# First layer of a four-turn kernel: value buffers, order of TensorE's products, denominators, router norm, and filler products at the turn's end

## The edit

Values get four SBUF buffers in place of two. TensorE makes them as halves of 512 tokens, placed one at a time between the spreads, with the first values in PSUM banks 0 and 1 and those of chunks 1 and 2 in banks 6 and 7. The running sums of the denominators are no longer made by a series of adds on VectorE: TensorE accumulates one product with the triangular matrix and seven with a matrix of ones. The scale of the routers' norm is worked out from the variance that the layer norm before has left, and GpSimd, not VectorE, multiplies by it. The products for the three k matrices start on each half of the transposed rows as it is ready. The second spread of chunk 0 lands in other banks, and its third one no longer waits for the move of the second. At the end of each turn TensorE makes 14 further products that nothing reads.

```diff
@@ -49,7 +49,12 @@
 LATE = 3
+VALS = 4
+HALVES_BEFORE = (0, 1, 1, 1, 1, 1, 0, 0)
+HALVES_AFTER = (0, 0, 0, 1, 1, 0, 0, 0)
+V_MOVED = {1: 4, 3: 5, 4: 6, 5: 7}
 KD = 5
+KEEP_AWAKE = 14
 DEPTH = 2
@@ -154,7 +159,6 @@
         ex = take([T, 48])
-        rsum = take([T, H0])
         alpha = take([T, H0])
@@ -164,7 +168,7 @@
         AB3T = take([N], BF16)
-        vsb = take([2, N])
+        vsb = take([VALS, N])
         sm = take([2, N])
@@ -198,7 +202,7 @@
         qkf, qkr = [v[:].rearrange("p (q t) w -> p q (t w)", q=2) for v in (xf, tmp2)]
-        qk3 = take([2, 3, N], BF16, route_end)
+        qk3 = take([2, 3, N], BF16, 12288)
         on = tmp[:].rearrange("p t w -> p (t w)")
@@ -284,6 +288,10 @@
         up_at = {v: i for i, v in enumerate(up_ring)}
+
+        def value_bank(c):
+
+            return 6 if c in (1, 2) else 0
@@ -496,6 +504,8 @@
             with nc.Fori(0, B, engines=(pool.engine,), hint_back_edge=True, head_slot={pool.engine: 0}) as b:
+                pool.wait_ge(S["rn"], 1)
+                pool.tensor_tensor(xr0[:], xn[:], bc(nr_y[:], [P, T, W], 2), ALU.mult).then_inc(S["xr"], T)
                 for c in range(CH):
@@ -506,7 +516,7 @@
                         pool.wait_ge(S["o"], c - 1)
-                    pool.tensor_tensor(ub[:, c % 2], vsb[:, c % 2], bsb[:, c % 2], ALU.mult).then_inc(S["ub"], 1)
+                    pool.tensor_tensor(ub[:, c % 2], vsb[:, c % VALS], bsb[:, c % 2], ALU.mult).then_inc(S["ub"], 1)
                 pool.wait_ge(S["s"], T)
@@ -601,31 +611,36 @@
                     act.wait_ge(S["v_ps"], c + 1)
-                    if c >= 2:
-                        act.wait_ge(S["cv"], c - 1)
-                        act.wait_ge(S["ub"], c - 1)
-                    act.copy(vsb[:, c % 2], pair(0)).then_inc(S["vsb"], 1)
-
-                for i in range(2):
-                    act.wait_ge(S["xrT_ps"], 4 * i + 4)
-                    act.activation(xr0T[:, i * HALF:i * HALF + HALF], PS[:, 6 + i, :], ACT.Identity,
-                                   scale=res["norm_w"][:, 0:1]).then_inc(S["xrT"], 1)
-                act.wait_ge(S["c3T_ps"], 1)
-                act.copy(cross3T[0:PCS * H0], PS[0:PCS * H0, 2:4, :].rearrange("p a n -> p (a n)")).then_inc(S["c3T"], 1)
-                move_v(0)
-                act.wait_ge(S["ab3T_ps"], 1)
-                act.copy(AB3T, pair(4)).then_inc(S["ab3T"], 1)
-                act.wait_ge(S["bx_ps"], 1)
-                act.copy(bsb[:, 0], pair(6)).then_inc(S["bsb"], 1)
-                move_v(1)
-                move_v(2)
-                for c in range(1, CH):
+                    if c >= VALS:
+                        act.wait_ge(S["cv"], c - VALS + 1)
+                        act.wait_ge(S["ub"], c - VALS + 1)
+                    act.copy(vsb[:, c % VALS], pair(value_bank(c))).then_inc(S["vsb"], 1)
+
+                def move_b(c):
+
                     act.wait_ge(S["bx_ps"], c + 1)
...
                         act.wait_ge(S["ub"], c - 1)
-                    act.copy(bsb[:, c % 2], pair(4)).then_inc(S["bsb"], 1)
-                    if c + 2 < CH:
-                        move_v(c + 2)
+                    act.copy(bsb[:, c % 2], pair(4 if c else 0)).then_inc(S["bsb"], 1)
+
+                move_v(0)
+                act.wait_ge(S["c3T_ps"], 1)
+                act.copy(cross3T[0:PCS * H0], PS[0:PCS * H0, 2:4, :].rearrange("p a n -> p (a n)")).then_inc(S["c3T"], 1)
+                for i in range(2):
+                    act.wait_ge(S["xrT_ps"], 4 * i + 4)
+                    act.activation(xr0T[:, i * HALF:i * HALF + HALF], PS[:, i, :], ACT.Identity,
+                                   scale=res["norm_w"][:, 0:1]).then_inc(S["xrT"], 1)
+                move_v(1)
+                act.wait_ge(S["ab3T_ps"], 1)
+                act.copy(AB3T, pair(4)).then_inc(S["ab3T"], 1)
+                move_b(0)
+                move_v(2)
+                move_b(1)
+                move_v(3)
+                for c in range(1, CH - 1):
+                    if c in V_MOVED:
+                        move_v(V_MOVED[c])
+                    move_b(c + 1)
                 act.wait_ge(S["rt_in"], 1)
@@ -1006,8 +1021,13 @@
                 dve.wait_ge(xn_tiles, b * T + T)
-                rms_scales(xn, xr0, range(T))
-                rms_apply(xn, xr0, range(T))
+                link(dve.tensor_tensor(nr_t[:], nr_y[:], nr_y[:], ALU.mult))
+                link(dve.tensor_tensor(nr_t[:], nr_t[:], mv[:, :, 1], ALU.mult))
+                link(dve.tensor_scalar(var[:], nr_t[:], 1e-6, None, ALU.add))
+                rsqrt(var[:], nr_y[:], nr_t[:], 2)
+                link(dve.scalar_tensor_tensor(nr_t[:], nr_y[:], -0.5, nr_y[:], ALU.mult, ALU.mult))
+                link(dve.tensor_tensor(nr_t[:], nr_t[:], var[:], ALU.mult))
+                dve.scalar_tensor_tensor(nr_y[:], nr_t[:], 1.5, nr_y[:], ALU.add, ALU.mult).then_inc(S["rn"], 1)
                 dve.wait_ge(S["lg"], 1)
@@ -1021,12 +1041,6 @@
                 dve.tensor_tensor(cross3[:, :, 2], rem, cross3[:, :, 1], ALU.subtract).then_inc(S["c3"], 1)
-                link(dve.memset(rsum[:, 0], 0.0))
-                for t in range(T - 1):
-                    ins = dve.tensor_tensor(rsum[:, t + 1], rsum[:, t], cross[:, t], ALU.add)
-                    if t < T - 2:
-                        link(ins)
-                ins.then_inc(S["rs"], 1)
                 dve.wait_ge(S0["act0"], 3)
@@ -1044,7 +1058,7 @@
                     dve.wait_ge(S["vsb"], c + 1)
-                    dve.tensor_tensor(pair(2), vsb[:, c % 2], pair(2), ALU.mult).then_inc(S["cv"], 1)
+                    dve.tensor_tensor(pair(2), vsb[:, c % VALS], pair(2), ALU.mult).then_inc(S["cv"], 1)
                     dve.wait_ge(S["cv"], c + 1)
@@ -1448,19 +1462,22 @@
                 transposes(xn, 6, None, "xnT_ps")
-                pe.wait_ge(S["xnT"], 2)
                 for t in range(T):
+                    if t % 4 == 0:
+                        pe.wait_ge(S["xnT"], t // 4 + 1)
                     ins = mm(PS[:, 4, 48 * t:48 * t + 48], xT[:, P * t:P * t + P], res["k123"][:])
                 ins.then_inc(S["lg"], 1)
-                transposes(xr0, 6, "xr", "xrT_ps")
-
-                def values(c):
-
-                    if c:
+
+                def value_half(i):
+
+                    c, hf = i // 2, i % 2
+                    if c == 2 or c >= 4:
                         pe.wait_ge(S["vsb"], c)
-                    for hf in range(2):
-                        ins = mm(PS[:, hf, :], res["vw"][:, P * c:P * c + P], xT[:, HALF * hf:HALF * hf + HALF])
-                    ins.then_inc(S["v_ps"], 1)
+                    elif c == 3:
+                        pe.wait_ge(S["bsb"], 1)
+                    ins = mm(PS[:, value_bank(c) + hf, :], res["vw"][:, P * c:P * c + P], xT[:, HALF * hf:HALF * hf + HALF])
+                    if hf:
+                        ins.then_inc(S["v_ps"], 1)
@@ -1470,56 +1487,79 @@
                 pe.wait_ge(S0["b_loaded"], 16 * len(LOAD_B))
-                values(0)
+                value_half(0)
+                value_half(1)
+                pe.wait_ge(S["ex"], 1)
+                den = PS[:, 5, 0:T * H0].rearrange("p (t h) -> p t h", h=H0)
+                mm(den, upper[:], ex[:, :, 0:16], stop=False)
+                for t in range(1, T):
+                    ins = mm(den[:, t:T], ones[:], ex[:, 0:T - t, 0:16], start=False, stop=(t == T - 1))
+                ins.then_inc(S["den_ps"], 1)
                 pe.wait_ge(S0["casts"], 4)
...
                 ins.then_inc(S["c3T_ps"], 1)
-                pe.wait_ge(S["rs"], 1)
-                mm(PS[:, 5, 0:T * H0], upper[:], ex[:, :, 0:16], stop=False)
-                mm(PS[:, 5, 0:T * H0], ones[:], rsum, start=False).then_inc(S["den_ps"], 1)
+                pe.wait_ge(S["vsb"], 1)
+                transposes(xr0, 0, "xr", "xrT_ps")
+                value_half(2)
                 pe.wait_ge(S["c3T"], 1)
                 spread(2, 0, cross3T, 0, "x_ps")
-                values(1)
+                value_half(3)
                 pe.wait_ge(S["ab3"], 1)
...
                 ins.then_inc(S["ab3T_ps"], 1)
+                value_half(4)
                 pe.wait_ge(S["ab3T"], 1)
                 pe.wait_ge(S["xrT"], 2)
-                spread(6, 64, AB3T, 0, "bx_ps")
+                spread(0, 64, AB3T, 0, "bx_ps")
+                spread(4, 0, AB3T, 0, "ax_ps")
+                value_half(5)
...
                     pe.wait_ge(S["o"], c + 1)
+                    if c == 0:
+                        pe.wait_ge(S["vsb"], 3)
                     for t in range(T):
...
-                for c in range(CH):
-                    if c:
-                        pe.wait_ge(S["bsb"], c + 1)
-                    spread(4, 0, AB3T, c, "ax_ps")
-                    if c + 2 < CH:
-                        values(c + 2)
+                pe.wait_ge(S["sm"], 1)
+                spread(2, 0, cross3T, 1, "x_ps")
+                value_half(6)
+                pe.wait_ge(S["t1"], 1)
```

(35 more changed lines are left out.)

## The program it belongs to

```python
# first layer, 16 heads, 64 values a head
p1 = sum(sin(a1 * n + b1) * c);  p2 = sum(sin(a2 * n + b2) * c)
cross = x @ k1.T + p1; diag = x @ k2.T; extra = x @ k3.T
values = einsum('bnw,hwa->bhna', x, value_weight)
cross, diag, extra = exp(clip(...)), exp(clip(...)), exp(clip(...))
num = cumsum(cross * values, axis=2) * p2e * extra + values * diag
den = cumsum(cross, axis=2) * p2e * extra + diag
out = num / den
s = einsum('bhna,hwa->bnw', out, output_weight)
# experts' input, ahead of the router's products
xr = x * rsqrt(mean(x * x) + 1e-6) * norm_w
...
```

## Baseline

| what | value |
|---|---|
| time, median of 3 | 2421.49 us |
| profiled execution | 2423.03 us, span 2420.6 us |
| TensorE matmul busy | 2075.5 us (86%) |
| TensorE weight load busy | 1205.1 us (50%) |
| VectorE busy | 1903.5 us (79%) |
| ScalarE busy | 1446.4 us (60%) |
| GpSimd busy | 602.4 us (25%) |
| mean granted TensorE clock | 0.938 of full speed |
| chain that ended last, by engine | PE 54%, DVE 22%, ACT 16%, issue 5% |

### One profiled run, no edit

How to read it: one execution, slowest core, us unless ns; L and a number is a source line. 1 busy time by engine, 2 the same in 40 slices (tenths; PEclk the granted TensorE clock), 3 DMA queues, 4 the chain that set the end, 5 groups by cost and what they waited for, 6 DMA issues and landing times.

```text
span 2420.6 us, 49362 instructions
## 1 busy us (share of the span) xinstructions
PE 2075.5 (86%) x18320; PEld 1205.1 (50%) x18320; DVE 1903.5 (79%) x3743; ACT 1446.4 (60%) x3066; POOL 602.4 (25%) x480
## 2 busy tenths in 40 slices
PE   5997899787799699978879969988788996998876
PEld 4675233556467423364647733336464772334745
DVE  7746898988765699888785579988887458998786
ACT  4334698748334379784733438967563344996664
POOL 2622000432252200134134310031505330004050
PEclk9998799999899789999989979999998996999999
DMA  4001200100000210011000031010100003001010
GB/s 159 1 1 48 60 12 7 35 21 20 19 1 1 77 33 9 19 24 32 16 10 1 1 86 27 9 30 12 33 14 9 1 1 93 20 12 34 5 34 22
DMA packets 63896, 63.28 MB, mean 26 GB/s; under 512 B 22000, under 2 KB 49200, under 8 KB 63152
## 3 DMA queue, kind: packets, MB, share of 16 engines
q1 hardware_dynamic: 60472, 57.27, 9.4%
q10 hardware_dynamic: 3192, 2.90, 0.4%
HBM read 24.68 MB, written 15.01 MB: 16 GB/s over the span
## 4 chain that ended last, share of the span: by engine, by line
PE 54%; DVE 22%; ACT 16%; issue 5%; DMA 2%; SPq 1%; POOL 0%; DVEq 0%; ACTq 0%; POOLq 0%
PE PS L1427 51%; ACT arena L775 9%; DVE arena L1160 3%; DVE arena L1270 2%; ACT arena L717 2%; DVE s_at L1245 1%; DVE arena L1238 1%; PE PS L1445 1%; DMA tmp<-xf 1%; DVE tmp L1245 1%; ACT arena L742 1%; ACT arena L783 1%; DVE arena L1368 1%; ACT x_in L789 1%; DVE mv L882 1%
## 5 line engine op out<-in xcount | busy, mean ns | idle before, releaser
L1427 PE MATMUL PS<-arena 128*32 128x256 f32 (+5 forms) x11328 | 787.2, 326 | 114.0 <-DVE arena L1160 26.0
L1427 PEld LDWEIGHTS PS<-arena 128*32 128x32 f32 (+5 forms) x11328 | 347.0, 118 | 553.3 <-ACT arena L717 203.1
L1160 DVE TENSOR_REDUCE arena<-PS 128x2 f32<-128x1024 f32 x512 | 592.6, 1216 | 30.5 <-PE PS L1427 29.2
L717 ACT ACTIVATE arena<-PS 128x512 f32<-128x512 f32 x944 | 513.3, 596 | 94.2 <-PE PS L1427 70.8
L670 ACT ACTIVATE arena<-PS 128x512 f32<-128x512 f32 x256 | 150.8, 598 | 245.5 <-PE PS L1427 245.4
L1427 PEld LDWEIGHTS PS<-w2e,arena 128*128 128x128 f32 x2048 | 246.0, 192 | 49.7 <-issue 49.7
L1123 DVE TENSOR_TENSOR arena<-PS,arena 128x512 f32<-128x512 f32 x128 | 86.4, 689 | 214.9 <-PE PS L1427 214.5
L1427 PE MATMUL PS<-w2e,arena 128*128 128x128 f32 x2048 | 247.4, 275 | 0.0
L775 ACT ACTIVATE arena<-PS,arena 128x128 f32<-128x128 f32 x512 | 234.0, 584 | 0.0
L520 POOL TENSOR_TENSOR zz<-zz,arena 128x512 f32<-128x512 f32 x104 | 135.4, 1302 | 271.5 <-DVE arena L1123 243.0
L1427 PE MATMUL PS<-wqkv,arena 128*128 128x512 f32 x384 | 180.1, 607 | 21.7 <-ACT arena L757 21.7
(11 more groups left out here) (309 smaller groups left out, 3298.2 us busy)
## 6 DMA issues: line engine op xcount, KB each, us to landing
arena<-arena SPq DMA_DIRECT2D x120, 128.0 KB, 2.3
scr_q<-arena SPq DMA_DIRECT2D x40, 128.0 KB, 2.4
scr_k<-arena SPq DMA_DIRECT2D x40, 128.0 KB, 2.4
arena<-scr_k SPq DMA_DIRECT2D x24, 200.0 KB
arena<-scr_q SPq DMA_DIRECT2D x24, 192.0 KB
scr_m<-arena SPq DMA_DIRECT2D x256, 1.0 KB
x_in<-in_x SPq DMA_DIRECT2D x5, 512.0 KB, 4.4
arena<-scr_m SPq DMA_DIRECT2D x128, 2.0 KB
```

The costliest lines, as they stand in the source:

```text
L717: act.activation(pb[:, n % 8, HALF * r:HALF * r + HALF], PS[:, (2 * n + r) % 3, :], ACT.Exp)\
L1160: dve.tensor_reduce(mxp[:, blk % 2, 2 * s:2 * s + 2, t, hf], PS[:, at:at + 2, :], AX, ALU.max)\
L1427: return pe.matmul(o, w, v, start=start, stop=stop, **kw)
```

## Timing with the edit

The edit hardly moved the run time (-0.38%).

The changed kernel takes 2413.14 us (median of 6 runs, 2411.86 to 2413.68) against 2421.81 us for the kernel before beside it: ratio 0.9962, interval 0.9952 to 0.9971. That is 8.7 us, where 34.5 us had been forecast.

What follows compares the result with a forecast made beforehand. Bound by dependencies first, by TensorE later. Head about 5, wait about 4, steady part 2 us make 11, taken as 10; three turns of 10 and 5 for the first make 35 us: 2387 us, 8 in 10 between 2374 and 2403.

Steps and rivals of the forecast that it cites:

- a clock gain: Turn's end into the next head: the fillers keep TensorE working while VectorE finishes, which should leave the clock up.
- a loss at the barrier: Turn's end: half-clock fillers outlast VectorE's tail, 2 us a turn; with multiplies 1 us late, some 2435 us; slower 0.04.
- The clock at the head of the turn: Head of a turn: full clock saves 1.8 us from the k products and 1 us from the transposes.
- The shorter head: Head of a turn: k products, transposes, starting on the first half and shorter denominators together save about 5 us.
- The start on the first half of the transposed rows: Head of a turn: starting on the first half saves 0.6 us.
- the shorter denominators: Head of a turn: shorter denominators save 1 to 2 us.
- The wait after the first chunk: Between first and second chunk: about 4 us saved of the 4.47 us that VectorE stands idle for TensorE.
- The steady part: Second chunk's multiply to the last one's: six chunks at about 5.0 in place of 5.30 us, 2 us saved.
- The first turn: First turn, which starts beside the loads with its own clock: given a gain of 5 us.

## Review

### Why the prediction was wrong

**The main cause: the fillers' instructions, not their work, made TensorE late at each change of turn.** This is the step that failed first: the forecast took the 14 products that nothing reads (the fillers) as free, and booked a clock gain from them. By time they were free: they ended 0.42 us before VectorE's last operation. But TensorE's next turn began 5.84 to 5.87 us after VectorE's end where it had been 1.64 to 1.70 us, three times, 12.6 us in all, each with a packet of TensorE's code loaded after the barrier. By counting, the fillers' 28 instructions put the end of TensorE's loop 18 instructions into a 38th block of code, where without them it ended inside the 37th. Without the fillers the kernel took 2402.26 us, with 14 fillers of 16 columns in place of 512 it took 2413.95 us, and with the full fillers and the loop's code placed 100 instructions further on 2394.9 us, against 2413.14 us for the change as made. The forecast had no term for code, and where it weighed a loss at the barrier it looked for it in the time that the fillers take. This is the loss that the runs show outright; the short head, below, took about as much from the forecast (4.2 us a turn, 12.5 us in three).

**The clock at the head of the turn.** The forecast took 1.8 us from the k products and 1 us from the transposes, at full clock. In the changed kernel the k products took 3.65 us and the transposes 1.57 us of weight loads, as before: nothing of the 2.8 us came. That is not only the late start's doing: with the same fillers on the kernel before, TensorE paused 2.1 us in place of 5.1, the transposes ran at full clock, and the k products still took 3.65 us. The fillers did not hold the clock there, and that kernel was no faster (ratio 1.0005, 0.9996 to 1.0015). With the loop's code 100 instructions further on, two turns of three had k products of 2.68 and 2.63 us and transposes of 0.86 us, and yet their head took 14.55 and 14.57 us, where the kernel without fillers, with both at half clock, had 14.89 and 14.67 us. So in these turns even a faster clock there was worth only 0.1 to 0.3 us to the head.

**The shorter head.** From TensorE's start to the first multiply about 5 us were to go, 2.8 of them by the clock just told; 0.8 us went. The start on the first half of the transposed rows gave what was forecast, 0.6 us, and a little more: the k products begin 1.79 us after TensorE's start, where it had been 2.65 us. The step that failed beside the clock is the 1 to 2 us from the shorter denominators: it booked the adds that VectorE no longer makes and left out the products that TensorE makes in their place. From the end of the exponentials to VectorE's first use of the denominators it took 3.66 us (637.38 to 641.04) in the changed kernel,

```profile
636.86 0.52 ACT L609 ACTIVATE arena<-arena 128x384 f32<-128x384 f32 x1 [3.93 <-DVE arena L1035]
...
641.04 0.29 DVE L1047 TENSOR_TENSOR arena<-PS,arena 128x128 f32<-128x128 f32 x1 [2.29 <-PE PS L1441]
```

and 3.57 us (639.37 to 642.94) in the kernel before:

```profile
638.85 0.52 ACT L599 ACTIVATE arena<-arena 128x384 f32<-128x384 f32 x1 [4.79 <-DVE arena L1015]
...
642.94 0.29 DVE L1033 TENSOR_TENSOR arena<-PS,arena 128x128 f32<-128x128 f32 x1 [0.70 <-PE PS L1427]
```

With less on VectorE, TensorE became the chain: this piece of the chain of waits in the changed kernel (read up to 640 us) has TensorE working without a break,

```profile
630.35 1.97 PE PS L1459 x8
632.31 7.79 PE PS L1441 x28
```

and the two value halves that stand ahead of the denominators took 3.67 us at half clock. The exponentials were ready at 637.38 us; the first denominator product ran at 639.08 us, and the last one ended at 640.93 us.

**The wait after the first chunk: right.** Forecast 4 us a turn, measured 4.3 us (9.27, 8.51, 9.27 to 4.72, 4.71, 4.72). It is the larger part of what the first layer gained.

**The steady part.** Forecast 2 us a turn, measured 0.4 us: 31.50 / 6 = 5.25 us a chunk and not 5.0. TensorE has fewer halves there, but in three of the six chunks VectorE's t1 waits 0.61 us for the ax spread, which stands behind eight out products that take 2.05 us together, and in three its multiply waits 0.3 to 0.5 us for TensorE too. One such wait of t1:

```profile
656.25 2.05 PE L1441 MATMUL PS<-wo,arena 128*128 128x128 f32 x16
...
658.93 1.22 DVE L1071 TENSOR_TENSOR arena<-arena,PS 128x1024 f32<-128x1024 f32 x1 [0.61 <-PE PS L1441]
```

No run changed that order; it is read from the trace.

**The end of the layer.** No term was given for it. From the last multiply to the experts it took 8.85, 7.44 and 5.84 us in place of 6.33: in the second turn the out products ran at a lower clock, 3.04 and 3.78 us for 2.05.

Together, for turns 2 to 4: 10 us a turn forecast; 4.5 us gained in the layer and 4.2 us lost again at the barrier. The first turn has no barrier before it: 5 us forecast, 5.0 us measured. That 5 had no sum behind it, and 3.9 of the 5.0 us are the wait after the first chunk (8.58 to 4.71 us), so the hit is luck. With the fillers left out the gain was 20.3 us (2422.59 to 2402.26), so even then the 34.5 us were too many, mostly by the head.

### What to carry to other kernels

Instructions that cost no time can still cost by their place. In a loop whose code is loaded anew in each turn (37 packets a turn here), count the engine's body in blocks of the fetch queue, and look after each edit at how long after the barrier each engine restarts; if one is late and the profile counts a further instruction packet a turn, shift the loop's code before judging the edit. And when work is taken off one engine in a chain, add up the other engine's stream at the clock that it has there before booking the gain.

### What the runs showed of the hardware

- A late restart of TensorE costs 4.2 us (5.87 for 1.66 us). It came where a further instruction packet moved after the barrier; it did not come with the jump 118 instructions into its block, nor with bodies that end inside the 37th, the head of the loop at the start of a block. With the jump about 7 instructions over the edge (22 narrow fillers) it came twice in three. What starts that load, and what part of the delay is the output write of 0.52 MB moving at the same time, was not tried.
- The granted clock can fall while TensorE has no break. In the changed kernel:

```profile
670.00:680.00 10.00, 10.00 (x50) 5.26 (x50) 8.38 (x6) 3.85 (x4) 8.75 (x5) 1.00 0.00 0
680.00:690.00 10.00, 10.00 (x53) 8.35 (x53) 7.95 (x10) 1.06 (x2) 5.88 (x3) 0.67 0.01 2
```

TensorE is busy in all of both stretches; the second begins with the router's products of 12 columns, nearly all weight load. The 0.67 is a mean of the two levels: read in stretches of 2 us the granted clock is 1.00 up to 682 us and 0.50 from 684 to 690 us. Without fillers the same place kept 1.00, so the router's products alone do not bring it about.
